# First batch of a transformer layer: rotations moved to ScalarE and GpSimd, loads and row transfers reordered

**Trace summary.** The page is one execution under the profiler, slowest core; times in us unless marked ns, Lnnn a source line. Parts: engine busy times, 40 slices in busy tenths (PEclk is TensorE's granted clock), DMA queues, the critical chain, the costliest instruction groups (busy, mean ns, idle before and its releaser), DMA issues.

```text
span 1854.8 us, 45688 instructions
## 1 busy us (share of the span) xinstructions
PE 1768.1 (95%) x18945; PEld 927.0 (50%) x18945; DVE 1406.4 (76%) x4347; ACT 828.9 (45%) x984; POOL 357.4 (19%) x358
## 2 busy tenths in 40 slices
PE   6799999999999999999999999999999999999798
PEld 3344555455554545545445455544555445554454
DVE  6886698857988489875997759986698857988334
ACT  1566223762248422574216742277222762247521
POOL 5213110222112220122202212023120222112100
PEclk8699999999999999999999999999999999999999
DMA  8422540334303533216222164022540334302000
GB/s 236 103 73 49 125 103 13 84 73 116 87 23 80 119 81 81 67 32 159 56 60 78 21 159 98 18 77 54 125 103 13 84 69 117 91 19 62 8 1 23
DMA packets 71662, 140.96 MB, mean 76 GB/s; under 512 B 17376, under 2 KB 36576, under 8 KB 65504
## 3 DMA queue, kind: packets, MB, share of 16 engines
q1 hardware_dynamic: 71456, 138.06, 30.2%
HBM read 73.80 MB, written 57.41 MB: 71 GB/s over the span
## 4 chain that ended last, share of the span: by engine, by line
PE 69%; DVE 12%; ACT 7%; issue 6%; DMA 3%; POOL 2%; SPq 0%; POOLq 0%; DVEq 0%; ACTq 0%
PE psum L596 20%; PE psum L566 19%; PE psum L668 8%; PE psum L555 6%; PE psum L582 6%; ACT region L846 5%; PE psum L520 4%; DVE mx L1162 3%; PE psum L497 3%; DMA k_st<-scratch 2%; PE psum L762 2%; DVE mx L1158 2%; PE psum L486 2%; DVE dump L1166 1%; POOL rstd L943 1%
## 5 line engine op out<-in xcount | busy, mean ns | idle before, releaser
L846 ACT ACTIVATE region<-psum 128x1024 f32<-128x1024 f32 x576 | 555.9, 1027 | 244.3 <-PE psum L596 243.7
L1162 DVE TENSOR_REDUCE mx<-psum 128x1 f32<-128x512 f32 (+2 forms) x1120 | 573.2, 525 | 101.8 <-PE psum L596 93.6
L566 PE MATMUL psum<-region,w 128*128 128x512 f16 x2048 | 519.9, 378 | 0.0
L596 PE MATMUL psum<-k_st,q_st 96*32 96x512 bf16 (+7 forms) x3768 | 457.1, 331 | 28.4 <-DVE mx L1158 7.6
L839 ACT ACTIVATE region<-psum 128x512 f16<-128x512 f32 x256 | 152.8, 597 | 556.8 <-PE psum L566 444.7
L596 PE MATMUL psum<-q_st,k_st 99*32 99x512 bf16 (+4 forms) x5976 | 329.0, 327 | 22.6 <-ACT region L846 12.4
L668 PE MATMUL psum<-region,v_all 128*32 128x256 f32 (+3 forms) x4096 | 321.4, 406 | 5.5 <-issue 3.4
L952 POOL TENSOR_SCALAR_AFFINE_SELECT region<-region 128x512 f32<-128x512 f32 x256 | 169.5, 681 | 717.4 <-ACT region L846 716.6
L566 PEld LDWEIGHTS psum<-region,w 128*128 128x128 f16 x2048 | 195.2, 97 | 213.3
L596 PEld LDWEIGHTS psum<-k_st,q_st 96*32 96x32 bf16 (+1 forms) x3768 | 151.0, 96 | 257.7 <-DVE mx L1166 49.9
L1166 DVE CUSTOM_DVE_ANT_0 dump<-psum,tri_sb 128x128 bf16<-128x128 f32 x896 | 234.8, 280 | 0.0
(11 more groups left out here) (102 smaller groups left out, 1222.0 us busy)
## 6 DMA issues: line engine op xcount, KB each, us to landing
scratch<-parts SPq DMA_DIRECT2D x62, 384.0 KB, 4.4
q_st<-scratch SPq DMA_DIRECT2D x31, 768.0 KB, 7.0
k_st<-scratch SPq DMA_DIRECT2D x31, 768.0 KB, 8.5
scratch<-parts SPq DMA_DIRECT2D x62, 256.0 KB, 4.5
region<-in_xt SPq DMA_DIRECT2D x8, 1024.0 KB, 11.1
x_res<-in_x SPq DMA_DIRECT2D x8, 1024.0 KB, 10.2
out<-y SPq DMA_DIRECT2D x16, 512.0 KB, 3.0
scratch<-parts SPq DMA_DIRECT2D x62, 128.0 KB, 4.3
```

The costliest lines, as they stand in the source:

```text
L566: mm = pe.matmul(psum[:, q, :], w1[:, c, o * P:(o + 1) * P], a[:, c, :], start=(c == 0 and i == 0), stop=(c == 7 and i == 1), skip_group_c ...
L596: mm = pe.matmul(psum[i:i + columns[0], bank, col:col + n], weights[..., at + i:at + i + columns[0]], moving, start=start, stop=stop, skip ...
L846: act.activation(probs[:, U % RING, 2 * h:2 * h + 2, :], psum[:, 2 * h:2 * h + 2, :], ACT.Exp, scale=SCALE).then_inc(exp_done, 1)
L1162: op = dve.tensor_reduce(mx[:, g % 2, j, t, a // BANK:a // BANK + 1], psum[:, bank, col:col + wide], AX.X, ALU.max)
```

**Starting point.**

| what | value |
| --- | --- |
| median of 3 runs | 1863.89 us (1863.87 to 1866.49) |
| profiled execution, its own time | 1856.52 us |
| its span in the profile | 1854.8 us |
| TensorE busy | 1768.1 us, 95% |
| VectorE busy | 1406.4 us, 76% |
| ScalarE busy | 828.9 us, 45% |
| GpSimd busy | 357.4 us, 19% |

**Reference program.**

```python
q, k = _rope(q, THETA), _rope(k, THETA)
scores = jnp.einsum('hbqd,hbkd->hbqk', q, k) * scale
scores = jnp.where(causal, scores, -jnp.inf)
attn = jax.nn.softmax(scores, axis=-1)
o = jnp.einsum('hbqk,hbkd->hbqd', attn, v)
x = _layernorm(x + o @ wo)
h = jnp.concatenate([x, -x], axis=-1)
h = jax.nn.relu(s0 * (h @ w0)) * 2
h = jax.nn.relu(s1 * (h @ w1)) * 2
x = _layernorm(x + s2 * (h @ w2))
```

**Change tried.**

- The loads of `k1`, `x_res` and `w_o` move behind the first stack (`k1`) and behind the stack of group 2 (the others); `xt` is loaded in two halves with a semaphore each.
- In the first batch, the rotations of n = 2 and 3: VectorE keeps only the swaps, directly behind its first splits; ScalarE copies the projection out of PSUM; GpSimd does both products and the sum. The second rotation has buffers of its own.
- `w0`: ScalarE scales both halves of `k0`, GpSimd subtracts them (before: VectorE subtracts, ScalarE scales).
- The rows of maxima of group 0 are sent ahead of the parts of n = 3 and of the stack of group 2.
- The first three groups' row-major products of the first batch run over 128 rows instead of 96; VectorE zeroes the rows 96 to 127 of `q_st` at the start.

```diff
-MX_ROPE_FIRST = (0, 2, 4, 0, 6, 0)
+WHOLE_ROWS = 3
@@ sync
             load_w(1, wq, wq_in)
-            sp.dma_start(x_t, xt[0].rearrange("(c p) n -> p c n", p=P)).then_inc(xt_loaded, 16)
+            sp.dma_start(x_t[:, :, 0:BANK], xt[0].rearrange("(c p) n -> p c n", p=P)[:, :, 0:BANK]).then_inc(xt_begun, 16)
+            sp.dma_start(x_t[:, :, BANK:S], xt[0].rearrange("(c p) n -> p c n", p=P)[:, :, BANK:S]).then_inc(xt_loaded, 16)
...
-            sp.dma_start(k1_u8, k1.rearrange("(c p) n -> p c n", p=P)).then_inc(w_in, 16)
-            sp.dma_start(k2_u8, k2.rearrange("(c p) n -> p c n", p=P)).then_inc(w_in, 16)
-            sp.dma_start(x_res[:, :, :], x[0].rearrange("(t p) d -> p t d", p=P)).then_inc(x_loaded, 16)
-            sp.dma_start(w_o[:, :, :], wo.rearrange("(c p) n -> p c n", p=P)).then_inc(wo_in, 16)
+            sp.dma_start(k2_u8, k2.rearrange("(c p) n -> p c n", p=P)).then_inc(k2_in, 16)
...
                 stack(b, 1)
-                if not first(b):
+                if first(b):
+                    store_parts(b, 2)
+                    max_rows(b, 0)
+                    store_parts(b, 3)
+                    stack(b, 2)
+                    sp.dma_start(x_res[:, :, :], x[0].rearrange("(t p) d -> p t d", p=P)).then_inc(x_loaded, 16)
+                    sp.dma_start(w_o[:, :, :], wo.rearrange("(c p) n -> p c n", p=P)).then_inc(wo_in, 16)
+                else:
                     load_x(b)
-                store_parts(b, 2)
-                store_parts(b, 3)
-                stack(b, 2)
-                max_rows(b, 0)
+                    store_parts(b, 2)
+                    store_parts(b, 3)
+                    stack(b, 2)
+                    max_rows(b, 0)
...
             store_parts(0, 1)
+            sp.dma_start(k1_u8, k1.rearrange("(c p) n -> p c n", p=P)).then_inc(w_in, 16)
             one(0, None)
@@ tensor, maxima
-                        mm = across(mx_bank(b, e), col, q_st[0:KR, buf, j, :], t * P, k_st[0:KR, buf, j, a:end], end - a,
-                                    start=True, stop=not masked)
+                        rows = P if first(b) and g < WHOLE_ROWS else KR
+                        mm = across(mx_bank(b, e), col, q_st[0:rows, buf, j, :], t * P, k_st[0:rows, buf, j, a:end],
+                                    end - a, start=True, stop=not masked)
@@ scalar
+            def copy_turned(n):
+                act.wait_ge(rest_done, n - 1)
+                act.wait_ge(swap_done, n + 1)
+                bank = qk_bank(0, n)
+                act.activation(turn_bufs[n - 2][1], psum[:, bank:bank + 2, :].rearrange("p b n -> p (b n)"), ACT.Copy)\
+                    .then_inc(ps_copied, 1)
+            def weights_0_2():
+                act.wait_ge(setup_step, 7)
+                act.wait_ge(k2_in, 16)
+                act.activation(w2[:, :, :], k2_u8, ACT.Identity, scale=2.0, bias=minus_one[:, 0:1])\
+                    .then_inc(weights_ready, 1)
+                act.activation(w0[:, :, :], k0_u8[:, 0:2, :], ACT.Copy, scale=s_sign[:, 0:1]).then_inc(w0_halves, 1)
+                act.activation(w0_less, k0_u8[:, 2:4, :], ACT.Copy, scale=s_sign[:, 0:1]).then_inc(w0_halves, 1)
...
-                    for n, part in ROUND_AT.values():
-                        round_part(b, n, part)
-                    mlp_weights()
+                    copy_turned(2)
+                    copy_turned(3)
+                    round_part(b, 2, 0)
+                    round_part(b, 2, 1)
+                    weights_0_2()
+                    round_part(b, 3, 0)
+                    round_part(b, 3, 1)
+                    weights_1()
+                    act.wait_ge(parts_done, 4)
@@ gpsimd
+            def turn_first(n):
+                swap_of, turn_of, rest_of = turn_bufs[n - 2]
+                pool.wait_ge(swap_done, n + 1)
+                pool.wait_ge(parts_done, n - 1)
+                pool.tensor_tensor(rest_of, swap_of, sin_sb[:, :], ALU.mult).then_inc(sin_done, 1)
+                pool.wait_ge(ps_copied, n - 1)
+                pool.tensor_tensor(turn_of, turn_of, cos_sb[:, :], ALU.mult).then_inc(cos_done, 1)
+                pool.wait_ge(sin_done, n + 1)
+                pool.wait_ge(cos_done, n + 1)
+                pool.tensor_tensor(turn_of, turn_of, rest_of, ALU.add).then_inc(turned_done, 1)
...
+                    if first(b):
+                        turn_first(n)
+                        split_first(n)
+                        if n == 3:
+                            pool.wait_ge(w0_halves, 2)
+                            pool.tensor_tensor(w0[:, :, :], w0[:, :, :], w0_less, ALU.subtract).then_inc(weights_ready, 1)
@@ vector
                 less_mid(1)
+                swap(2)
+                swap(3)
...
-                    for n in MX_ROPE_FIRST:
-                        take(late, 1)
-                        take(steps, n)
-                    take(steps, MX_FIRST - sum(MX_ROPE_FIRST))
+                    take(steps, MX_FIRST)
...
+            dve.memset(q_st[96:128, :, :, :], 0.0).then_inc(ready, 1)
             rope_first()
-            dve.wait_ge(w_in, 16 * 6)
-            dve.tensor_tensor(w0_diff, k0_u8[:, 0:2, :], k0_u8[:, 2:4, :], ALU.subtract)\
-                .then_inc(setup_step, 1)
+            dve.wait_ge(k0_in, 16 * 4)
```

More of the change, by code:

```diff
@@ L207, in build @@
         k1_u8 = bits[:, 4 * F:12 * F].rearrange("p (c n) -> p c n", c=8)
-        w0_diff = bits[:, 14 * F:18 * F].bitcast(F16).rearrange("p (c n) -> p c n", c=NC)
+        w0_less = bits[:, 14 * F:18 * F].bitcast(F16).rearrange("p (c n) -> p c n", c=NC)
         k2_u8 = bits[:, 12 * F:14 * F].rearrange("p (c n) -> p c n", c=8)
@@ L249, in build @@
         setup_step, weights_ready = sem("setup_step"), sem("weights_ready")
+        k0_in, k2_in = sem("k0_in"), sem("k2_in")
         x_loaded = sem("x_loaded")
+        xt_begun = sem("xt_begun")
+        ps_copied = sem("ps_copied")
+        w0_halves = sem("w0_halves")
         xt_loaded = sem("xt_loaded")
@@ L329, in _ @@
             sp.dma_start(tri_sb[:, :], tri).then_inc(tri_in, 16)
-            sp.dma_start(k0_u8, k0.rearrange("(c p) n -> p c n", p=P)).then_inc(w_in, 16)
+            sp.dma_start(k0_u8, k0.rearrange("(c p) n -> p c n", p=P)).then_inc(k0_in, 16)
             for n, s in enumerate((s0, s1, s2)):
-                sp.dma_start(s_in[:, n:n + 1], s.partition_broadcast(P)).then_inc(w_in, 16)
-            sp.dma_start(k1_u8, k1.rearrange("(c p) n -> p c n", p=P)).then_inc(w_in, 16)
-            sp.dma_start(k2_u8, k2.rearrange("(c p) n -> p c n", p=P)).then_inc(w_in, 16)
-            sp.dma_start(x_res[:, :, :], x[0].rearrange("(t p) d -> p t d", p=P)).then_inc(x_loaded, 16)
-            sp.dma_start(w_o[:, :, :], wo.rearrange("(c p) n -> p c n", p=P)).then_inc(wo_in, 16)
+                sp.dma_start(s_in[:, n:n + 1], s.partition_broadcast(P)).then_inc(k0_in, 16)
+            sp.dma_start(k2_u8, k2.rearrange("(c p) n -> p c n", p=P)).then_inc(k2_in, 16)
             def first_stack():
@@ L504, in project_qk @@
                 bank = qk_bank(b, n)
-                if h == 0:
+                if first(b) and n == 0:
+                    pe.wait_ge((xt_begun, xt_loaded)[h], 16)
+                elif h == 0:
                     if n == 0:
                         pe.wait_ge(xt_loaded, b * 16 + 16)
-                        if not first(b):
-                            pe.wait_ge(mx_read, b * MXB)
+                        pe.wait_ge(mx_read, b * MXB)
                     elif n == 1:
@@ L793, in _ @@
             pe.wait_ge(id_in, 16)
-            pe.wait_ge(ready, 1)
+            pe.wait_ge(ready, 2)
             one(0, None)
@@ L821, in round_part @@
             def round_part(b, n, part):
+                bufs = turn_bufs[n - 2 if first(b) else 0]
                 if part == 0:
@@ L827, in round_part @@
                     act.wait_ge(turned_done, b * 4 + n + 1)
-                    act.activation(parts[:, n % 2, 0, :], turned, ACT.Copy).then_inc(hi_done, 1)
+                    act.activation(parts[:, n % 2, 0, :], bufs[1], ACT.Copy).then_inc(hi_done, 1)
                 else:
                     act.wait_ge(rest_done, b * 4 + n + 1)
-                    act.activation(parts[:, n % 2, 1, :], rest, ACT.Copy).then_inc(mid_done, 1)
+                    act.activation(parts[:, n % 2, 1, :], bufs[2], ACT.Copy).then_inc(mid_done, 1)
             def mlp(f, k, b=None):
@@ L874, in attention, with weights_1 @@
                         .then_inc(at_copied, 1)
-            def mlp_weights():
-                act.wait_ge(setup_step, 8)
+            def copy_turned(n):
[11 more added lines that the diff above has]
+                act.activation(w0_less, k0_u8[:, 2:4, :], ACT.Copy, scale=s_sign[:, 0:1]).then_inc(w0_halves, 1)
+            def weights_1():
+                act.wait_ge(w_in, 16)
                 act.activation(w1[:, :, :], k1_u8, ACT.Identity, scale=w1_scale[:, 0:1], bias=w1_bias[:, 0:1])\
                     .then_inc(weights_ready, 1)
```

(36 more changed lines are left out.)

**Outcome.** The kernel needs nearly the same time, 0.4% less.

| | before | changed |
| --- | --- | --- |
| median, 5 runs each | 1863.87 us (1857.87 to 1866.49) | 1853.05 us (1851.8 to 1855.03) |
| profiled execution, its own time | 1856.52 us | 1853.05 us |
| its span | 1854.8 us | 1851.2 us |
| VectorE busy | 1406.4 us | 1409.7 us |
| GpSimd busy | 357.4 us | 371.7 us |

The kernel is faster: the ratio is 0.996, 95% interval 0.9943 to 0.9978, that is some 4 to 11 us (the two medians themselves differ by 10.8 us, a quotient of 0.994). The kernel before scatters by 8 us and more. In the runs taken beside the experiments its median was 1860.44 us (25 runs) and 1859.95 us (13 runs), some 7 us above the changed kernel's. The two profiled executions differ by 3.5 us only, since the one of before is faster than all five runs of its median.

The account below looks back on a forecast made before the run. The prediction took the first batch's serial opening as the bound, with VectorE limiting its first maxima. Savings of 4.8 + 5.3 + 1.5 = 11.6 us, less a possible 0.6, gave about 11: 1853 us, range 1848.5 to 1859.

Parts of the forecast that it names:

- VectorE's time in the first maxima: From 35.8 to 65.1 us: the rotations' adds, swap, multiply and their wait leave VectorE, saving 5.3 us.
- The limit, VectorE and not TensorE: From 35.8 to 65.1 us VectorE was said to set the pace, even with TensorE at half clock.
- The rows of maxima: From their issue to the first score: sent ahead of stores and a stack load, 4.2 instead of 5.7 us, saving 1.5.
- The first stack: Opening chain: last stack transfer about 2.6 instead of 6.38 us; first reduction at 31.0 instead of 35.8, 4.8 us.
- the halved load of xt: Start of the opening: TensorE starts perhaps 1.4 us sooner, of which only 0.6 arrives because of GpSimd's k_st memset.
- ScalarE and GpSimd: Before the first exponentials: their moved work ends near 61 us, just too late for scores at 60.4, perhaps costing 0.6 us.
- The memset of `q_st`: At the start: estimated 10 us, holds VectorE and GpSimd to 24 us; GpSimd's chain ends near 80 us, total 1871 us.
- what the opening saves shifts everything behind it: After the first batch's opening: later stages keep their instructions, so the opening's saving should shift them all.

**Why the prediction was right in sign and size, and where its sum was wrong.**

The main cause: the changed kernel starts the first attention scores 7.65 us earlier (64.37 against 72.02 us), because VectorE works through the first maxima without the rotations between them and because the rows of maxima are sent at once when they are ready. With only the rotations put back on VectorE the scores came 5.1 us later and the median rose from 1853.05 to 1857.83 us, a ratio of 0.9982 (0.9971 to 0.9994) to the kernel before: the rows sent early bring about a third by themselves. With only the rows sent last again the scores came 9.0 us later, the median was 1858.96 us, and the ratio to the kernel before was 0.9997 (0.9983 to 1.0011): the moved rotations by themselves bring nothing.

- VectorE's time in the first maxima, forecast at 5.3 us: it was 5.5 us between the two traces (23.8 against 29.3 us). The limit, VectorE and not TensorE, was named rightly. With 96 rows in place of 128 in its products TensorE ran at its lower level of 1.2 GHz under these maxima, and 48 reductions still took 22.32 us against 22.31.
- The rows of maxima, forecast at 1.5 us: it was 2.6 us from issue to first score (5.8 to 3.2 us), and the term was seen too narrowly. It was priced as a transfer slowed by others. What made it indispensable beside the moved rotations is the order of the queue: once the maxima are ready at 61 us instead of 66, a queue that first stores the parts of n = 3 and waits to stack group 2 issues the rows only at 65.84 us.
- The first stack, the step that failed. The last transfer of the stacked K took 6.38 us from issue to landing before; this was laid to the loads of k1, x_res and w_o around it, 2.6 us were forecast without them, and the first reduction at 31.0 instead of 35.8 us. It came at 36.22 us, so 4.8 us of the sum were worth -0.4. Two things each held it. The stack was there at 35.06 us, against 35.13 us before; with the loads put back ahead of it the first product came at 35.99 us, and with the stores behind it held back at 34.52 us. So neither the loads nor the stores explain the 6.38 us. They were for the most part a queue of the stack's own transfers: six of K with 128 KB each kept all DMA engines busy until 33 us, at 119 to 124 GB/s in the run with the stores held back, and another 1.5 us passed between their last bytes and the first product. The forecast of 2.6 us was taken from the small row transfers, which have 8 KB. Why the rate is so low stays open: the stores moved 406 GB/s in the changed kernel and 213 when issued alone, with all engines busy each time. The Trainium skill (SBUF — State Buffer, section Door 1: The DMA port swizzle) says that a transfer's rate depends on how many of the 16 DMA ports its partitions reach, and gives 104 GB/s for a transfer of 1 MiB to partitions 0 to 15; each of these transfers writes 16 partitions. The measured 119 to 124 GB/s are of that size but above it, and no run here changed the partitions.
- The second thing that held the first reduction: VectorE was not free until 36.2 us. Two of its setup operations, three elements a row, took 2.3 us each while GpSimd multiplied; moved ahead to where GpSimd was idle they took 0.15 to 0.17 us. The prediction reckoned that the rotations leave VectorE, and not that GpSimd's work would hold what remains; it thought of the sharing only for the memset. By the Trainium skill (SBUF — State Buffer, section Who interferes with whom) VectorE and GpSimd share one pair of ports as an exclusive lock, and where an operation of VectorE needs the shared pair, the one of the two that comes second waits for the other's whole instruction. The traces agree: s_sign ends at 33.35 us and GpSimd's product at 33.33 us, s_abs at 35.83 us and GpSimd's sum at 35.81 us.
- The third part of that term, the halved load of xt, was forecast at 0.6 us and brought about 0.5: VectorE's last split operation before the stack starts at 26.09 instead of 26.57 us.
- ScalarE and GpSimd, forecast to be ready near 61 us and to cost 0.6 us: they ended at 61.35 and 60.46 us. Since the scores came at 64.4 and not 60.4 us, nothing waited for them, and the 0.6 us did not arise.
- The memset of `q_st`, the feared way to the slower side: it ran on 6144 words in 5.18 us, not on 12288 elements in 10, and ended at 7.80 us, before VectorE's next work at 11.88 us. GpSimd's own memset took 10.34 us as before, and its first product started at 13.39 us. (The 0.83 ns an element do not come from the `mx` memset, as the prediction had it: 0.22 us for 192 elements are 1.15 ns. GpSimd's memset of `k_st` has 0.84 ns, 10.34 us for 12288.)

So the forecast of 1853 us and a gain of 11 us met the median of 1853.05 us partly by luck. Its terms add to 7.7 us when measured, and the kernel before's median in the 25 later runs (1860.44 us) is 7.4 us above the changed kernel's; the 10.8 us between the first two medians are no evidence for the failed term. That what the opening saves shifts everything behind it holds only roughly: 5.1 us of later first scores moved the median by 4.8 us with the rotations put back, but 9.0 us moved it by 5.9 us with the rows sent last. The two traces differ by 3.6 us at the end. The one of before was a fast execution (1856.52 us), and the changed kernel's had one more gap of TensorE, 1.92 us at 80 us, with the lower clock behind it.

**What to carry to other kernels.**

Before work is moved to an engine that shares its memory access with the limiting one, list what the limiting engine still does beside it: a reduction of 512 columns from PSUM took 0.68 us at most, with GpSimd busy for 9.1 of 10 us as well as with it busy for 4.2 of 10 in the kernel before, but a three-element operation in SBUF took 2.3 us instead of 0.15. When one link of a serial chain gets shorter, read again what the next link queues behind; here the moved rotations gained nothing without the reordering of the transfer queue. A long time from issue to landing should be laid to other traffic only when moving that traffic away shortens it: here that brought 0.9 us at most, and the time was the stack's own. And a transfer of 128 KB behind others like it is not priced by one of 8 KB.

**What the runs showed of the hardware.**

- GpSimd's w0 subtraction (4.06 us) ended 0.33 us before VectorE's last split operation began in the changed kernel. Shifted by 4 us, by stores that came later, it stretched that operation from 0.28 to 4.04 us, and the first scores moved from 64.4 to 68.1 us. The change stands close to an edge.
- With products over 128 rows the granted clock stayed at its upper level (2.4 GHz) from 40 to 50 us, with 96 rows at the lower one, with TensorE waiting for the same VectorE in both. VectorE's 48 reductions took 22.31 and 22.32 us, so it was worth nothing there.
- TensorE stood still for 1.5 to 2.0 us with no wait of its own in the five traces where x_res and w_o were loaded right before. In the changed kernel the DMA engines were fully busy through most of it (share 1.03 at 80 to 82 us), with 96 rows their share was falling already when it began (0.62 at 82.25 to 82.5 us). It is missing in the two traces with these loads early and in the one with the rows of maxima sent last. A second such gap, 1.6 to 2.8 us at 104 to 114 us, stands in all eight traces, the kernel before's too. The cause was not tested; a rival is the program's code, whose own DMA queue moved 3 packets (0.05 MB) between 60 and 84 us in the changed kernel and which could come late behind data.
